# Two graph layers on one core: edge sums for node pairs, a later exp, and products on split operands

## The chip, the cores and the metric

The kernel runs on one core of one Trainium2 chip. The metric is the time of one execution on the device, in microseconds (us); lower is better. TensorE multiplies matrices into PSUM, VectorE (DVE) and ScalarE (ACT) work element by element, GpSimd (POOL) issues the gathers and scatters whose addresses come from a table, SyncE (SP) and ScalarE issue the plain DMAs, and 16 DMA engines move the data between HBM and SBUF.

## The reference, cut to what matters

There are 50,000 nodes with 256 features in fp32 and 25,000 edges (`src`, `dst`); `dst` is drawn with a lean to the low numbers.

```python
h = relu(layernorm(x))
# first block: attention over a node's edges, then a gated unit
s = leaky_relu(bn(concat(h[src], h[dst]) @ W_align.T + b_align))
e = exp(s - segment_max(s, src)[src])
attn = e / (segment_sum(e, src)[src] + 1e-8)
context = elu(segment_sum(attn * bn(h[dst] @ W_att.T + b_att), src))
x = x + gru(context, h)
# second block: two layers of sums over edges with two products each
h = batchnorm(relu(layernorm(x)), g0, b0)
for W1, b1, g, bt, W2, b2 in the two layers:
    agg = segment_sum(h[src], dst, num_segments=n)
    h = relu(batchnorm((h + agg) @ W1 + b1, g, bt))
    h = relu(h @ W2 + b2)
x = x + h
```

## The kernel before

Nodes are worked on in groups of 512, as four tiles of 128 (P = 128, T = 4): NG = 98 groups. Edges are padded to 25,088: ET = 196 tiles of 128, EG = 49 groups of 512. Each phase is a function with a block of its own and code written out for each engine; semaphores order the work inside, and a barrier of all engines stands between phases. `over_all` runs a `step(at)` over the groups, and `at.shift(-2)` in it is the part of the step that works on the group before last, so that parts of different groups stand one after another in an engine's queue. Nothing reorders them: the order in the code is the order on the engine. A ring of 2 or 4 buffers (`at.slot(n)`) lies behind each name.

The phases in order: constants and edge keys; the norm of x (`norm_phase`); a sort of the edges by `src` and by `dst` (`sort_phase`, `sorted_phase`), which scatters each edge's key and its other end to its place in DRAM; weights; the attention (`attend_phase`); the gated unit (`gru_phase`); then for each of two layers the edge sums (`segment_phase`, tag sg), an input half (`gin_in_phase`, gi) and an output half (`gin_out_phase`, go).

The sort goes by the low seven bits of the node's number first and by the rest after. So the edges of nodes n and n + 128 follow one another where n's bit 7 is clear; such nodes are also the same row of two neighbouring tiles.

Edge sums. For a tile of 128 sorted edges GpSimd gathers the 128 rows of the other ends (L1298). TensorE spreads the tile's keys over rows (`sg_keyrow`, L1326), VectorE makes a 128x128 mask of equal keys (`sg_same`, L1372), and TensorE multiplies mask and rows (`sg_total`, L1340), after which every edge's row holds the sum over its node's edges in the tile. ScalarE copies it (L1389) and SP stores it to `raw`. Where a node's edges run on over a tile's end, a short repair follows at the phase's end. `edges.last` says for each node where its last edge stands, or a place out of bounds.

Input half. GpSimd gathers for each tile of nodes the row of `raw` that `last` names (L1897, four per group, rows without an edge skipped), VectorE adds it to the node's own row (L2000), TensorE turns it (L1409) and multiplies (L1912), ScalarE copies (L1957, L1959) and adds the bias (L1947), in the first layer VectorE adds a term by the node's degree (L1981), and takes statistics (L1985, L1987). The result goes to DRAM turned, as `yT`.

Output half. ScalarE applies the norm and relu to `yT` (`go_aT`, L2072), TensorE multiplies in fp32 (`go_prod`, L2096), VectorE adds the bias (`go_lin`, L2111); the first layer's relu is ScalarE's (L2060), the second layer adds x1 on VectorE (L2118). The gated unit already works on split operands: each fp32 matrix is cast to a type that TensorE takes in one pass (the upper part), the rest is the lower part (`split_lower`, L57), and three products stand for one (`split_products`, L64).

Attention. For a group of edges ScalarE copies the four sums out of two PSUM banks (`evacuate`, L489), copies the turned means (`turned`, L496) and does the exp of the elu (`exps`, L500) for the group before last. The second pair of sums on TensorE (L325) goes into the banks that the copies of the first pair empty. VectorE makes the masks of the next group, the mean of this one, then `linear` of the group before last (L421, and the min, L424), then `finish` of the one before that (L431).

## Time and profile before

| | |
|---|---|
| median of three runs | 6101.37 us (6097.55 to 6106.19) |
| the profiled execution | 6101.91 us, its span 6100.2 us |
| busy: PE, DVE, ACT, POOL | 5274.9, 4118.9, 2734.7, 2511.4 us |
| HBM read, written | 672.76 MB, 514.00 MB |

A row of busy times by stretch gives the stretch's bounds, its length, then busy us and (x instructions) of PE, PEld (weight loads), DVE, ACT and POOL, then the mean granted TensorE clock as a share of full speed, the mean busy share of the 16 DMA engines, and GB/s. A row in order of time gives its start, how long the merged instructions took, engine, line, operation, output<-input, and in brackets the idle time ahead of it and who ended it. A row of a group gives line, engine, operation, shapes and count, then busy us and mean ns of one, then the idle time ahead and who ended it. A queue's row gives packets, MB and the time of its packets as a share of the 16 engines' time. An fp32 product is recorded as two instructions. Names carry a prefix for the phase: atd attention, gru gated unit, sg edge sums, gi and go the two halves of a layer, srt the sort.

### The profile page before, as it was taken

How to read it: one execution, taken by the hardware profiler on the slowest of the kernel's cores; microseconds unless marked ns; L12 is line 12 of the kernel's file. 1: busy time of each engine (PE TensorE's matmuls, PEld its weight loads, DVE VectorE, ACT ScalarE, POOL GpSimd, SP SyncE). 2: the span in 40 equal slices, each digit the busy share in tenths (PEclk: the TensorE clock that was granted, in tenths of full speed). 3: DMA queues.
4: the chain of work that ended last, by engine and by line, in shares of the span. 5: the costliest groups of instructions: out<-in, count | busy, mean ns of one | idle time of the engine just before them, and what ended most of it. 6: DMA issues, size and time to landing. Idle time of an engine off the chain costs nothing. (4 is left out here: it accounts for less than half of the span.)

```text
span 6100.2 us, 95980 instructions
## 1 busy us (share of the span) xinstructions
PE 5274.9 (86%) x24458; PEld 4029.4 (66%) x24458; DVE 4118.9 (68%) x11550; ACT 2734.7 (45%) x4672; POOL 2511.4 (41%) x2603
## 2 busy tenths in 40 slices
PE   7998888758879999999999987588879975888798
PEld 6886666547768888888888866344458764444577
DVE  7778999857757777777777752377753322555566
ACT  5663333323435555555555542244446632444333
POOL 2223555534423333333333337577720076777100
PEclk7778999979989999999999988799989987999899
DMA  8992000045544444444444436588879865777899
GB/s 275 327 335 74 1 1 1 1 133 184 182 131 142 140 138 138 138 139 139 138 139 139 140 108 210 174 271 260 252 227 296 258 208 176 238 225 219 289 392 375
DMA packets 902975, 1121.25 MB, mean 184 GB/s; under 512 B 82229, under 2 KB 699107, under 8 KB 902887
## 3 DMA queue, kind: packets, MB, share of 16 engines
q1 hardware_dynamic: 493862, 595.52, 31.1%
q10 hardware_dynamic: 311232, 358.44, 16.8%
q0 software_dynamic: 97792, 166.35, 9.8%
q8 instruction: 26, 0.43, 0.0%
q14 instruction: 63, 0.51, 0.0%
HBM read 672.76 MB, written 514.00 MB: 195 GB/s over the span
## 5 line engine op out<-in xcount | busy, mean ns | idle before, releaser
L1897 POOL DMA_INDIRECT gi_a<-raw,all_dst_last x784 | 841.2, 1073 | 240.1 <-issue 236.8
L1499 POOL TENSOR_TENSOR gru_rstd<-gru_rstd,all_minus_half 128x4 f32<-128x4 f32 x98 | 102.5, 1046 | 1178.8 <-DVE gru_shift L1720 1178.8
L2111 DVE TENSOR_TENSOR go_lin<-go_prod,go_wide 128x512 f32<-128x512 f32 x392 | 271.2, 692 | 378.0 <-PE go_prod L2096 374.6
L2000 DVE SCALAR_TENSOR_TENSOR gi_sum<-gi_a,gi_has,gi_r 128x256 f32<-128x256 f32 x784 | 328.4, 480 | 271.3 <-DMA gi_a<-raw,all_dst_last 260.0
L1490 POOL DMA_INDIRECT gru_c<-context,all_src_last x392 | 452.5, 1154 | 116.2 <-issue 104.9
L1614 ACT ACTIVATE gru_new<-gru_pre,gru_bias 128x512 f32<-128x512 f32 x196 | 142.1, 725 | 758.7 <-DVE gru_pre L1684 758.7
L1409 PEld LDWEIGHTS gi_turn<-all_ident,gi_sum 128*128 128x128 f32 x1568 | 182.3, 147 | 370.4 <-issue 309.7
L2072 ACT ACTIVATE go_aT<-go_yt,all_coef 128x512 f32<-128x512 f32 x392 | 296.4, 803 | 286.3 <-DMA go_yt<-yT 275.3
L1409 PE MATMUL gi_turn<-all_ident,gi_sum 128*128 128x128 f32 x1568 | 225.1, 290 | 224.1 <-DVE gi_sum L2000 223.4
L2096 PE MATMUL go_prod<-all_w2b,go_aT 128*128 128x256 f32 x1568 | 364.6, 387 | 51.3 <-ACT go_aT L2072 51.3
L1340 PE MATMUL sg_total<-sg_msg,sg_same 128*128 128x256 f32 x784 | 255.1, 482 | 144.4 <-DMA sg_msg<-z,all_dst_otherT 70.9
L2096 PEld LDWEIGHTS go_prod<-all_w2b,go_aT 128*128 128x128 f32 x1568 | 291.9, 191 | 124.4 <-ACT go_aT L2072 70.2
L2096 PE MATMUL go_prod<-all_w1b,go_aT 128*128 128x256 f32 x1568 | 350.6, 384 | 26.0 <-ACT go_aT L2072 26.0
L1298 POOL DMA_INDIRECT sg_msg<-z,all_dst_otherT x196 | 186.8, 953 | 433.9 <-issue 429.6
L1912 PE MATMUL gi_prod<-gi_sumT,all_w1a 128*128 128x512 f32 x784 | 362.3, 606 | 0.0
L1912 PE MATMUL gi_prod<-gi_sumT,all_w2a 128*128 128x512 f32 x784 | 360.6, 604 | 0.0
L1372 DVE TENSOR_SCALAR sg_same<-sg_keyrow,sg_keys 128x128 f32<-128x128 f32 x392 | 110.4, 344 | 367.0 <-PE sg_keyrow L1326 367.0
L874 ACT COPY srt_run<-srt_hist 128x392 f32<-128x392 f32 x392 | 186.8, 489 | 381.5 <-PE srt_hist L834 381.5
L2096 PEld LDWEIGHTS go_prod<-all_w1b,go_aT 128*128 128x128 f32 x1568 | 294.4, 191 | 82.6 <-ACT go_aT L2072 34.4
L838 PE MATMUL srt_look<-srt_run,srt_ohlT 128*128 128x392 f32 x784 | 329.5, 502 | 0.0
L1389 ACT COPY sg_out<-sg_total 128x256 f32<-128x256 f32 x392 | 146.0, 372 | 375.2 <-PE sg_total L1340 364.8
L885 POOL DMA_INDIRECT src_sorted<-all_src_pay,srt_place x196 | 188.0, 959 | 289.7 <-DVE all_src_pay L785 244.9
(352 smaller groups left out, 14724.1 us busy)
## 6 DMA issues: line engine op xcount, KB each, us to landing
yT<-gi_y ACTq DMA_DIRECT2D x194, 512.0 KB
go_yt<-yT SPq DMA_DIRECT2D x194, 512.0 KB
raw<-sg_out SPq DMA_DIRECT2D x98, 512.0 KB
nrm_x<-in_x SPq DMA_DIRECT2D x97, 512.0 KB
h<-nrm_h ACTq DMA_DIRECT2D x97, 512.0 KB
hT<-nrm_hT SPq DMA_DIRECT2D x97, 512.0 KB
gru_hT<-hT SPq DMA_DIRECT2D x97, 512.0 KB
gru_x<-in_x SPq DMA_DIRECT2D x97, 512.0 KB
```

Source lines behind the costliest of these rows:

```text
L838: pe.matmul(look[l][:, 0:AC], ohlT[l][s][:, k, :].bitcast(F32), run[l][k % 2][:, :], start=True, stop=True).then_inc(s_look[l], 1)
L874: act.copy(run[l][(k + 1) % 2][:, :], H[l]).then_inc(s_run[l], 1)
L885: pool.indirect_dma_start(edges.sorted, bass.IndirectOffsetOnAxis(ap=place[l][g % 2][:, k:k + 1], axis=0), edges.pay[:, T * g + k, :], Non ...
L1340: pe.matmul(total[k][:, 0:W], same[s][:, k, :], msg[s][:, k, :], start=True, stop=True).then_inc(s_tot, 1)
L1409: ins = pe.transpose(bank[:, k * P:(k + 1) * P], src[:, k, c * P:(c + 1) * P], C.ident[:, :])
L1490: pool.indirect_dma_start(c4[g % 4][:, k, :], None, ctx_dram, bass.IndirectOffsetOnAxis(ap=edges.last[:, n:n + 1], axis=0)).then_inc(s_c[g ...
L1897: pool.indirect_dma_start(a4[at.slot(4)][:, k, :], None, raw, bass.IndirectOffsetOnAxis(ap=edges.last[:, n:n + 1], axis=0), bounds_check=d ...
L1912: ins = pe.matmul(prod[s][o][:, :], w[:, k, o * P:(o + 1) * P], sumT[s][:, k, :], start=k == 0, stop=k == KC - 1)
L2000: dve.scalar_tensor_tensor(out=sum4[s][:, k, :], in0=a4[s][:, k, :], scalar=has[:, bass.ds(T * g + k, 1)], in1=r4[s][:, k, :], op0=ALU.mul ...
L2072: act.activation(aT[s][:, c, :], yt[at.slot(4)][:, c, :], ACT.Relu, bias=coef[:, 1, c:c + 1], scale=coef[:, 0, c:c + 1]).then_inc(s_aT, 1)
L2096: ins = pe.matmul(prod[s][j][:, k, :], aT[s][:, c, (2 * j + k) * P:(2 * j + k + 1) * P], w[:, c, :], start=c == 0, stop=c == KC - 1)
L2111: dve.tensor_tensor(lin[at.slot(2)][:, 2 * j:2 * j + 2, :], prod[at.slot(2)][j][:, :, :], wide[:, :, :], ALU.add).then_inc(s_lin, 1)
```

## The change

1. In the attention ScalarE's exp works on the group three back instead of two, and VectorE's `finish` on the group four back, ahead of `linear` instead of behind it; SP's store of the result follows one group later.
2. The edge sums of both layers are written in rows of 512 for a pair of nodes: two masks and two products per tile of edges, one for each node of the pair. The row of keys that a mask compares with is now the pair's key, the node's number with bit 7 cleared, which the sort carries as a third payload column. `last` names one row per pair.
3. The input halves gather one 512-wide row per pair, two gathers per group instead of four, and add in two wide instructions instead of four.
4. The first layer's output half works on split operands; the second layer's is as it was. ScalarE's relu and store come one group later there.

The diff, cut to its core:

```diff
 def attend_phase, VectorE, step(at):
                     average(at)
+                    if not at.below(4):
+                        finish(at.shift(-4))
                     if not at.below(2):
                         linear(at.shift(-2))
-                    if not at.below(3):
-                        finish(at.shift(-3))
 def attend_phase, ScalarE, step(at):
                     if not at.below(1):
                         turned(at.shift(-1))
-                    if not at.below(2):
-                        exps(at.shift(-2))
+                    if not at.below(3):
+                        exps(at.shift(-3))
 def attend_phase, SyncE, store(at):
-                    if not at.below(4):
-                        store_out(at.shift(-4))
+                    if not at.below(5):
+                        store_out(at.shift(-5))
...
 the edge sums: segment_phase becomes pair_sums_phase
-    W = D + 1 if weighted else D
+    W = 2 * D
-        same = [sp.sb(f"same{s}", [P, T, P]) for s in range(4)]
+        same = [sp.sb(f"same{s}", [P, T, 2, P]) for s in range(4)]
+        ids = [sp.sb(f"ids{s}", [P, 3, T]) for s in range(4)]
 TensorE, key_rows(at)
-                        ins = pe.matmul(keyrow[at.slot(2)][:, k, :], keys[s][:, k:k + 1].to_broadcast([P, P]), C.ident[:, :],
+                        ins = pe.matmul(keyrow[at.slot(2)][:, k, :], ids[s][:, 1, k:k + 1].to_broadcast([P, P]), C.ident[:, :],
                                         start=True, stop=True)
 TensorE, sums(at)
-                        pe.matmul(total[k][:, 0:W], same[s][:, k, :], msg[s][:, k, :], start=True, stop=True).then_inc(s_tot, 1)
+                        for j in range(2):
+                            ins = pe.matmul(total[k][:, j * D:(j + 1) * D], same[s][:, k, j, :], msg[s][:, k, :], start=True, stop=True)
+                        ins.then_inc(s_tot, 1)
 VectorE, masks(at)
+                        for j in range(2):
+                            ins = dve.tensor_scalar(same[s][:, k, j, :], keyrow[at.slot(2)][:, k, :], ids[s][:, 2 * j, k:k + 1], None,
+                                                    ALU.is_equal)
+                        ins.then_inc(s_same, 1)
...
 gin_in_phase, GpSimd and VectorE
-                    for k in range(T):
-                        n = T * g + k
-                        pool.indirect_dma_start(a4[at.slot(4)][:, k, :], None, raw,
+                    for j in range(2):
+                        n = 2 * g + j
+                        pool.indirect_dma_start(a4[at.slot(4)][:, 2 * j:2 * j + 2, :].rearrange("p k c -> p (k c)"), None, raw,
                                                 bass.IndirectOffsetOnAxis(ap=edges.last[:, n:n + 1], axis=0),
...
-                    for k in range(T):
-                        dve.scalar_tensor_tensor(out=sum4[s][:, k, :], in0=a4[s][:, k, :], scalar=has[:, bass.ds(T * g + k, 1)],
-                                                 in1=r4[s][:, k, :], op0=ALU.mult, op1=ALU.add).then_inc(s_sum, 1)
+                    for j in range(2):
+                        dve.scalar_tensor_tensor(out=sum4[s][:, 2 * j:2 * j + 2, :], in0=a4[s][:, 2 * j:2 * j + 2, :],
+                                                 scalar=has[:, bass.ds(2 * g + j, 1)], in1=r4[s][:, 2 * j:2 * j + 2, :],
+                                                 op0=ALU.mult, op1=ALU.add).then_inc(s_sum, 1)
...
 gin_out_phase with split = x1 is None (first layer alone)
+                                if split:
+                                    node = slice((2 * j + k) * P, (2 * j + k + 1) * P)
+                                    ins = split_products(pe, prod[s][j][:, k, :], (a_up[s][:, c, node], a_low[s][:, c, node]),
+                                                         [p[:, c, :] for p in w_parts], c == 0, c == KC - 1)
+                                    continue
...
+                def parts(at):
+                    g, s = at.g, at.slot(2)
+                    dve.wait_ge(s_aT, KC * g + KC)
+                    if not at.below(2):
+                        dve.wait_ge(s_prod, 2 * (g - 1))
+                    dve.tensor_copy(a_up[s][:, :, :], aT[s][:, :, :]).then_inc(s_up, 1)
+                    dve.wait_ge(s_up, g + 1)
+                    split_lower(dve, a_low[s][:, :, :], aT[s][:, :, :], a_up[s][:, :, :]).then_inc(s_low, 1)
...
+                    if not at.below(1):
+                        parts(at.shift(-1))
+                    if not at.below(2):
+                        total(at.shift(-2))
```

ScalarE in the attention, from the start of the phase; rows of before, then of after (atd_low is the exp):

```order
L489 COPY atd_raw<-atd_total 128x257 x8
L496 COPY atd_meanT<-atd_turn 128x512 x2
L489 COPY atd_raw<-atd_total 128x257 x4
L496 COPY atd_meanT<-atd_turn 128x512 x2
L500 ACTIVATE atd_low<-atd_low 128x1024
```

```order
L490 COPY atd_raw<-atd_total 128x257 x8
L497 COPY atd_meanT<-atd_turn 128x512 x2
L490 COPY atd_raw<-atd_total 128x257 x4
L497 COPY atd_meanT<-atd_turn 128x512 x2
L490 COPY atd_raw<-atd_total 128x257 x4
L497 COPY atd_meanT<-atd_turn 128x512 x2
L501 ACTIVATE atd_low<-atd_low 128x1024
```

The first exp stands one group's copies further back, and each later one too.

VectorE in the attention, one step of the loop's lead-in, before and after (atd_out is `finish`, atd_lin and atd_low are `linear`):

```order
L396 TENSOR_SCALAR atd_same<-atd_keyrow,atd_keys,atd_wts 128x128 x4
L404 TENSOR_SCALAR atd_inv<-atd_raw 128x4
L406 RECIPROCAL atd_inv<-atd_inv 128x4
L409 TENSOR_SCALAR atd_mean<-atd_raw,atd_inv 128x256 x4
L411 TENSOR_TENSOR atd_share<-atd_raw,atd_inv 128x4
L421 SCALAR_TENSOR_TENSOR atd_lin<-all_offset,atd_share,atd_prod 128x256 x4
L424 TENSOR_SCALAR atd_low<-atd_lin 128x1024
L431 SCALAR_TENSOR_TENSOR atd_out<-atd_low,atd_lin 128x1024
```

```order
L396 TENSOR_SCALAR atd_same<-atd_keyrow,atd_keys,atd_wts 128x128 x4
L404 TENSOR_SCALAR atd_inv<-atd_raw 128x4
L406 RECIPROCAL atd_inv<-atd_inv 128x4
L409 TENSOR_SCALAR atd_mean<-atd_raw,atd_inv 128x256 x4
L411 TENSOR_TENSOR atd_share<-atd_raw,atd_inv 128x4
L431 SCALAR_TENSOR_TENSOR atd_out<-atd_low,atd_lin 128x1024
L421 SCALAR_TENSOR_TENSOR atd_lin<-all_offset,atd_share,atd_prod 128x256 x4
L424 TENSOR_SCALAR atd_low<-atd_lin 128x1024
```

The same instructions; atd_out now stands ahead of atd_lin and works on a group one further back.

TensorE in the first edge sums, the head of its loop, before and after (ISA and REGISTER_ALU rows are waits and register work):

```order
L148 ISA
L1324 REGISTER_ALU
L1326 MATMUL sg_keyrow<-all_ident,sg_keys 128x128 x4
L1335 ISA
L1337 REGISTER_ALU
L1339 REGISTER_ALU
L1340 MATMUL sg_total<-sg_msg,sg_same 128x256
```

```order
L148 ISA
L598 REGISTER_ALU
L600 MATMUL sg_keyrow<-all_ident,sg_ids 128x128 x4
L609 ISA
L611 REGISTER_ALU
L613 REGISTER_ALU
L615 MATMUL sg_total<-sg_msg,sg_same 128x256 x2
```

The keys' rows are as many as before, and each tile of edges has two products where it had one, behind the same waits.

## Rows read from the trace of the kernel before

**Rows 1.** Busy time by stretch, the phases of the text in their order.

```profile
1287.00:1735.00 448.00, 361.20 (x1972) 308.87 (x1971) 327.80 (x938) 169.23 (x348) 190.47 (x199) 0.97 0.55 174
...
3610.00:3890.00 280.00, 190.25 (x822) 160.21 (x822) 62.93 (x252) 72.99 (x196) 189.32 (x200) 0.80 0.61 186
...
3918.00:4490.00 572.00, 457.13 (x1568) 232.33 (x1568) 437.23 (x888) 259.70 (x392) 431.02 (x388) 0.96 0.81 251
...
4490.00:4866.00 376.00, 354.36 (x1584) 297.86 (x1584) 137.77 (x207) 242.57 (x294) 3.09 (x4) 0.96 0.89 274
...
5136.00:5690.00 554.00, 450.66 (x1568) 235.38 (x1568) 316.12 (x693) 240.18 (x392) 409.84 (x397) 0.94 0.70 218
...
5690.00:6100.00 410.00, 364.59 (x1568) 291.91 (x1568) 255.01 (x294) 148.78 (x196) 0.00 (x0) 0.97 1.04 375
```

**Rows 2.** ScalarE in order of time, one group of the attention phase.

```profile
1499.87 1.06 ACT L500 ACTIVATE atd_low<-atd_low 128x1024 f32<-128x1024 f32 x1 [4.45 <-DVE atd_low L424]
...
1500.84 0.63 ACT L489 COPY atd_raw<-atd_total 128x257 f32<-128x257 f32 x2
...
1502.05 0.81 ACT L489 COPY atd_raw<-atd_total 128x257 f32<-128x257 f32 x2 [0.58 <-PE atd_total L325]
```

**Rows 3.** TensorE in order of time, the same stretch.

```profile
1501.34 1.11 PE L325 MATMUL atd_total<-atd_msg,atd_same 128*128 128x257 f32 x4 [1.37 <-ACT atd_raw L489]
...
1503.15 3.62 PE L341 MATMUL atd_prod<-all_w_att,atd_meanT 128*128 128x256 f32 x16
...
1506.61 1.05 PE L314 MATMUL atd_keyrow<-all_ident,atd_keys 128*128 128x128 f32 x8
...
1507.50 1.03 PE L325 MATMUL atd_total<-atd_msg,atd_same 128*128 128x257 f32 x4
...
1509.91 1.11 PE L325 MATMUL atd_total<-atd_msg,atd_same 128*128 128x257 f32 x4 [1.37 <-ACT atd_raw L489]
```

**Rows 4.** Groups of instructions in the first edge sums.

```profile
L1298 POOL DMA_INDIRECT sg_msg<-h,all_dst_otherT x196 | 185.4, 946 | 74.5 <-issue 56.1 <-POOLq L95 15.1 <-PE sg_total L1340 3.4
```

**Rows 5.** Groups of instructions in the first layer's input half.

```profile
L1897 POOL DMA_INDIRECT gi_a<-raw,all_dst_last x392 | 435.9, 1112 | 120.1 <-issue 118.6 <-POOL gi_a L1888 0.9 <-DVE gi_sum L2000 0.6
...
L1981 DVE SCALAR_TENSOR_TENSOR gi_y<-gi_deg,all_lift,gi_lin 128x512 f32<-128x512 f32 x196 | 140.4, 746 | 16.8 <-ACT gi_lin L1947 16.1
...
L1985 DVE BATCH_NORM_STATS2 gi_stats_now<-gi_y 128x6 f32<-128x512 f32 x194 | 124.0, 681 | 0.0
...
L1987 DVE COPY gi_stats<-gi_stats_now 128x12 f32 x88 | 15.3, 174 | 12.5
```

**Rows 6.** DMA queues between 3920 and 4480 us.

```profile
q10 hardware_dynamic: 25978, 50.10, 23.3%
...
q0 software_dynamic: 18621, 17.51, 12.0%
```

**Rows 7.** Groups of instructions in the sort.

```profile
L885 POOL DMA_INDIRECT src_sorted<-all_src_pay,srt_place x196 | 188.0, 959 | 289.7 <-DVE all_src_pay L785 244.9 <-issue 44.8
```

**Rows 8.** TensorE in order of time, second layer's input half.

```profile
5501.22 1.04 PE L1409 MATMUL gi_turn<-all_ident,gi_sum 128*128 128x128 f32 x8
...
5505.61 1.09 PE L1409 MATMUL gi_turn<-all_ident,gi_sum 128*128 128x128 f32 x8
```

**Rows 9.** Groups of instructions, whole span and windows around the shapes named.

```profile
L2096 PE MATMUL go_prod<-all_w1b,go_aT 128*128 128x256 f32 x1568 | 350.6, 384 | 26.0 <-ACT go_aT L2072 26.0
...
L2111 DVE TENSOR_TENSOR go_lin<-go_prod,go_wide 128x512 f32<-128x512 f32 x392 | 271.2, 692 | 378.0 <-PE go_prod L2096 374.6
...
L716 DVE CAST srt_term_up<-all_terms 128x392 fp32r<-128x392 f32 x2 | 0.7, 355 | 0.0
...
L57 DVE TENSOR_TENSOR gru_h_low<-gru_hT,gru_h_up 128x1024 fp32r<-128x1024 f32 x98 | 120.1, 1226 | 233.0 <-ACT gru_h_up L1587 233.0
```

**Rows 10.** TensorE in order of time, the gated unit's phase.

```profile
2503.04 0.40 PE L64 MATMUL gru_r<-gru_c_low,all_w_ih_upper 128*128 128x512 f32 x1
...
2503.28 0.40 PE L64 MATMUL gru_z<-gru_h_up,all_w_hh_upper 128*128 128x512 f32 x1
```

## What the change should do, forecast before it ran

> **What bounds the kernel now.** I read the busy times by stretch first, cut where the phases begin and end, because the phases run one after another with a barrier between them: each has its own limit, and the shares of the whole span tell little [rows 1]. The six stretches that the change touches are the attention phase (448 us), the first edge sums (280), the first layer's input half (572) and output half (376), and the second layer's input half (554); the second edge sums are like the first. The second output half (410 us) is not touched and serves as a yardstick of what the DMA engines can do. The reader should see in each row which engine is nearly full, and where none is.
>
> In the attention phase none is full: TensorE is busy 361 of 448 us, VectorE 328. There I read the order of time. A group takes 8.57 us (second pair of sums at 1501.34 and again at 1509.91), and in it TensorE starts the first pair of sums at 1507.50 and the second pair only at 1509.91 [rows 3]. The second pair needs a PSUM bank that ScalarE empties, and ScalarE stands at the exp, for which it had waited 4.45 us on VectorE's min [rows 2]. So a loop runs through three engines: product, min, exp, copy, sum, product.
>
> In the edge sums GpSimd is the pace: a gather is 0.946 us and about 0.3 us of issue behind it [rows 4], and four make 5.0 us per group of 512 edges. In both input halves it is GpSimd again: 1.112 + 0.31 us in the first (120.1 us of idle over 392 gathers) [rows 5], and in the second 409.84 us for 397 of them, 1.03 us, with the same idle [rows 1]; at four per group of 512 nodes that is 5.65 and 5.36 us; TensorE is busy only 457 of 572 and 451 of 554 us [rows 1]. In the first output half TensorE is the pace: 350.6 us for 98 groups, 3.58 each [rows 9], of a stretch of 376 [rows 1].
>
> **Attention, exp one group later.** In its step g ScalarE now does the exp of group g-3, whose min VectorE finished in its step g-1, so the 4.45 us wait and the 1.06 us of exp no longer stand ahead of the first copy. What is late next: the second pair needs the first pair's copy, which begins 0.71 us after the product that it reads (1501.34 to 1502.05) and releases the next product 0.50 us after its own start (1500.84 to 1501.34) [rows 2, 3]. So the pair-to-pair gap falls from 2.41 to 1.21 us, and the group from 8.57 to 7.37. VectorE's work stays 328/49 = 6.7 us [rows 1]; its finish now stands ahead of the linear part, reads an exp that is a group old, and waits for nothing. SP stores the result a group later out of four slots. The ceiling is 49 x 1.20 = 59 us; with 0.7 us between VectorE and TensorE some of it comes back, and the first and last groups have no such loop, so I take 1.0 us a group: **-49** (bounds -59 and 0, the last if the loop closes elsewhere).
>
> **Edge sums for both nodes, twice.** Per group GpSimd's four gathers stay (5.0 us). TensorE gets eight 128x256 products (16 records) in place of four. Such a burst of 16 takes 3.46 us from its start to the next instruction's (1503.15 to 1506.61), the key rows 0.89 us (1506.61 to 1507.50) [rows 3]: 4.35 us, under 5.0. VectorE's masks of a group are made while the sums of the group before run, so TensorE has no new wait. VectorE's 63 us, nearly all masks, and ScalarE's 73 us of copies at most double, to 126 and 146 of 280 us [rows 1]. The store grows from 0.5 to 1 MB a group. The DMA engines' busy share is 0.61 of 280 us, 3.5 us a group, of which about half is the store; rows of 2 KB cost 80 ns each (23.3% of 560 us of 16 engines over 25978 packets) [rows 6], 512 x 80 / 16 = 2.6 us, so 1.7 + 2.6 = 4.3 us. Everything is hidden beneath GpSimd, but three things now stand within 0.7 us of each other. If it all hides, the price is the longer last group and the wider repair of the rows cut at a tile's end (about 3 us); if a tenth leaks, 5 us more. I take 8 each: **+16** (bounds +6 and +50).
>
> **One gather per pair, both input halves.** Four gathers per group become two. Does a gather with twice the bytes cost GpSimd more? The scatter of 12-byte rows takes 0.959 us [rows 7] and the gather of 1 KB rows 0.946 [rows 4], both of 128 rows: the cost goes by rows, so two are 2.8 us a group and GpSimd is out. What ends last next:
> TensorE, back to back where it had caught up: turns start at 5501.22 and 5505.61, 4.39 us a group, products included [rows 8].
> VectorE, in the first layer: two wide sums instead of four narrow ones at about 0.70, two lifts at 0.746, two statistics at 0.681 and a copy of 0.174: 4.4 us at most [rows 5]. In the second layer without the lifts, 2.9.
> DMA engines, in the first layer: 0.81 of 572 us = 463 us now [rows 1]. The indices that the reference draws name 17,475 nodes with an edge in 13,899 pairs, so 17,475 rows of 1 KB become 13,899 of 2 KB. The gathers now take 12.0% of 560 us = 67 us [rows 6], 61 ns a row; at 80 to 122 ns a row (the price of a 2 KB row, or twice that of a 1 KB row) they take 70 to 106. That makes 466 to 502 us, 4.75 to 5.1 us a group at a share of 1; the second output half reaches a share of 1.04 [rows 1], so 4.6 to 4.9. In the second layer 0.70 x 554 = 388 us, with the same addition 391 to 427, 4.0 to 4.35 a group, under TensorE.
> I take 4.8 for the first (5.65 now; 98 x 0.85 = **-83**; bounds 4.4 and 5.2: -122 and -44) and 4.5 for the second (98 x 0.86 = **-84**; bounds 4.4 and 4.9: -94 and -45).
>
> **First output half on split operands.** TensorE: 24 single-pass products of 256 columns in place of 8 fp32 ones (16 records). In the gated unit's phase a single-pass product of 512 columns, load and all, starts 0.24 us after the one before [rows 10]; an fp32 record of 256 columns takes 3.46/16 = 0.22 us and one of 128 columns 0.89/8 = 0.11 [rows 3]. The single-pass product of 512 thus costs what an fp32 record of 256 costs, and one of 256 is nearest to the record of 128: 0.11 to 0.14 us, 2.7 to 3.3 us a group (the bound above is 0.22, 5.2 us). VectorE becomes the pace: lin 2 x 0.692, lower part 1.226, and a cast of 128x1024. The cast of 392 columns took 0.355 us [rows 9], which is 0.93 for 1024 if it all goes by columns and 0.7 if some 0.15 of it is fixed, as a copy of 12 columns in 0.174 [rows 5] suggests; I take 0.75, and 1.226, the two-source pass, as the bound above. Sum 3.36, with the wait between cast and lower part 3.45 us; the bound above is 3.9. ScalarE: 243/98 = 2.5 us [rows 1]. Against 3.58 now: -0.13 a group, -13, and 4 us more at the ends for the weights' parts and the deeper pipeline. **-8** (bounds -25 and +38).
>
> **Small things.** Keys, payload and pair table add some ten VectorE instructions of 0.2 to 0.5 us in the setup, and the scatters' payload 4 bytes; **+3**.
>
> Sum: -49 +16 -83 -84 -8 +3 = -205. The profiled execution took 6101.9 us itself (span 6100.2) and lies 0.5 us from the median of the three runs, 6101.4, so no correction: **5897 us**.
>
> **Rivals.**
> The first input half reaches TensorE's pace, since packets get shorter as the engines fill: 4.45 us instead of 4.8, -34, 5863 us. For it: the second output half moves 375 GB/s over 410 us, the first input half 251 [rows 1]; its 157 MB at 375 are 418 us, less than TensorE's 98 x 4.39 = 430. Against it: the shares, of which only 1.04 was ever seen. A page bears on it: the Trainium skill (DMA: Bandwidth & Descriptors, section Where 436 GB/s comes from) puts the HBM side of a core at about 358 GB/s, by which the estimate for those 157 MB is 437 us, 4.46 a group and 5864 us in all. The trace passes that figure in one phase and does not show it as a limit here.
> DMA-bound input halves. Both stay at their DMA sums without the last few per cent (5.2 and 4.9 us a group): +39 +39, 5975 us. For it: the share of 0.81 already; against it: 1.04 is reached elsewhere. It decides from 4.8 us a group on.
> A gather costs by its bytes. Two gathers of 2 x 1.112 + 0.3 are 5.05 us, in the second layer 4.74: +25 +24, 5946 us. Against it stand the 12-byte scatters.
> The exp's move doesn't do what it says: the loop closes through VectorE, which now does finish before linear, and the group stays near 8.5: 5946 us.
> The cast runs at the two-source speed, or single-pass products of 256 columns start no closer than 0.16 us: the first output half at 3.9 us a group instead of 3.45, 5941 us.
> The other side: the edge sums' bursts run at TensorE's lower clock. The granted clock there is 0.80 on the mean of 1.2 and 2.4 GHz, with TensorE busy 190 of 280 us, while at 354 of 376 us it is 0.96 [rows 1]. At half clock a group needs 2 x 4.35 = 8.7 us, and both phases cost 2 x 49 x 3.7 = 363 us: 6276 us with the rest as forecast. It decides from 7.1 us a group on. Against it: more work between the idle gaps goes with the higher clock in every row.
>
> **How the numbers follow.** Forecast 0.57 (own range 5845 to 5950), TensorE's pace 0.14, DMA-bound 0.11, by bytes 0.04, exp 0.07, cast or loads 0.05, low clock 0.02. The range 5835 to 5985 takes in the first six. A measurement of this kernel can tell about 0.2% (12 us) from no change; faster by more: 0.97, within: 0.01, slower: 0.02.
>
> **What would show it.** Attention: no wait of ScalarE ahead of its exp, groups of 7.4 us. Edge sums: first to last gather still 245 us, TensorE at a clock above 0.9. Input halves: GpSimd idle half the time, TensorE's turns 4.4 to 4.8 us apart, the DMA share near 1 in the first. First output half: VectorE without a gap, the cast near 0.75 us. I am wrong if the edge sums lengthen by over 30 us each, or if the input halves stay above 5.2 us a group.

## The result, and the profile after

The changed kernel takes **5824.2 us** (median of four runs, 5821.0 to 5828.5) against 6103.8 us for the kernel before on the same chip: ratio 0.954, 95% interval 0.953 to 0.956. The forecast was 5897 with a range of 5835 to 5985: the direction was right, but the gain of 280 us is larger than the 205 forecast, and the time lies 11 us below the lower end of the range.

The profiled execution spans 5823.8 us, 276.4 less than before. Busy time by stretch, the stretches of [rows 1] in their order, with bounds where the phases begin and end now:

```profile
1295.00:1690.00 395.00, 361.87 (x1970) 305.13 (x1969) 326.42 (x938) 174.38 (x348) 205.82 (x199) 0.97 0.62 197
3560.00:3840.00 280.00, 241.50 (x1214) 207.65 (x1214) 112.42 (x448) 115.25 (x197) 187.37 (x198) 0.94 0.84 279
3876.00:4358.00 482.00, 440.29 (x1568) 224.38 (x1568) 413.64 (x692) 257.77 (x392) 211.55 (x193) 0.98 0.94 320
4358.00:4695.00 337.00, 311.35 (x2394) 297.59 (x2395) 302.87 (x416) 247.13 (x298) 10.06 (x11) 0.95 0.93 308
4964.00:5414.00 450.00, 424.36 (x1568) 231.73 (x1568) 297.12 (x498) 238.39 (x392) 202.13 (x201) 0.97 0.87 291
5414.00:5824.00 410.00, 364.63 (x1568) 291.94 (x1568) 255.06 (x294) 148.76 (x196) 0.00 (x0) 0.97 1.04 375
```

The attention is 53 us shorter with nearly the same busy times, the input halves 90 and 104, the first output half 39 by these bounds; the stretch of the edge sums has the same length, with TensorE busy 241 us in place of 190; the second output half, not touched, reads the same. Measured from one instruction's first start to its last (or to the next phase's first), which is sharper than bounds set by hand:

| part | before | after | difference | forecast |
|---|---|---|---|---|
| attention, first to last product of sums | 406.8 | 350.9 | -55.9 | -49 |
| two edge sums, first gather to the next half's first copy | 303.4 + 290.2 | 310.3 + 297.9 | +14.6 | +16 |
| first input half, first to last copy of turned rows | 547.8 | 457.5 | -90.3 | -83 |
| second input half, the same | 520.0 | 416.5 | -103.5 | -84 |
| first output half, first relu to the next phase's first gather | 359.3 | 310.8 | -48.5 | -8 |
| from the norm's last turn to the attention | 803.7 | 803.6 | -0.1 | +3 |
| the norm of x, not touched | 456.6 | 463.2 | +6.6 | 0 |

The rest of the span, gated unit and second output half included, gave +0.7. The norm of x took 457 to 467 us in the fourteen profiled executions of this study, whatever the kernel, so its 6.6 us are no effect of the change.

### The profile page after: what moved, and what is told of

Read it like the earlier page. It is cut to its first block and busy times, and to the rows that moved or that the text cites. A ratio compares the mean times of both kernels' runs of the same rounds, so it can differ in the third digit from the quotient of the medians.

```text
span 5823.8 us, 98093 instructions
## 1 busy us (share of the span) xinstructions
PE 5291.3 (91%) x26028; PEld 4108.9 (71%) x26028; DVE 4338.7 (74%) x11755; ACT 2820.9 (48%) x4672; POOL 2120.2 (36%) x2211
## 5 line engine op out<-in xcount | busy, mean ns | idle before, releaser
L1898 POOL DMA_INDIRECT gi_a<-raw,all_dst_last x392 | 413.5, 1055 | 451.2 <-DVE gi_sum L2004 384.0
L1491 POOL DMA_INDIRECT gru_c<-context,all_src_last x392 | 472.5, 1205 | 116.4 <-issue 105.2
L2085 ACT ACTIVATE go_aT<-go_yt,all_coef 128x512 f32<-128x512 f32 x392 | 296.5, 804 | 287.4 <-DMA go_yt<-yT 273.0
L647 DVE TENSOR_SCALAR sg_same<-sg_keyrow,sg_ids 128x128 f32<-128x128 f32 x784 | 211.6, 343 | 276.5 <-PE sg_keyrow L600 273.9
L615 PE MATMUL sg_total<-sg_msg,sg_same 128*128 128x256 f32 x1568 | 368.8, 389 | 50.3 <-DMA sg_msg<-z,all_dst_otherT 21.3
L664 ACT COPY sg_out<-sg_total 128x512 f32<-128x512 f32 x392 | 229.4, 585 | 294.6 <-PE sg_total L615 294.6
L615 PEld LDWEIGHTS sg_total<-sg_msg,sg_same 128*128 128x128 f32 x1568 | 293.9, 192 | 104.0 <-issue 52.4
L1986 DVE BATCH_NORM_STATS2 gi_stats_now<-gi_y 128x6 f32<-128x512 f32 x392 | 260.5, 686 | 102.4 <-ACT gi_y L1948 97.7
L2004 DVE SCALAR_TENSOR_TENSOR gi_sum<-gi_a,gi_has,gi_r 128x512 f32<-128x512 f32 x392 | 277.1, 749 | 72.2 <-issue 40.6
L57 DVE TENSOR_TENSOR gru_h_low<-gru_hT,gru_h_up 128x1024 fp32r<-128x1024 f32 x98 | 120.2, 1226 | 233.0 <-ACT gru_h_up L1588 233.0
```

Of the source, the lines that this page charges most:

```text
L615: ins = pe.matmul(total[k][:, j * D:(j + 1) * D], same[s][:, k, j, :], msg[s][:, k, :], start=True, stop=True)
L647: ins = dve.tensor_scalar(same[s][:, k, j, :], keyrow[at.slot(2)][:, k, :], ids[s][:, 2 * j, k:k + 1], None, ALU.is_equal)
L664: act.copy(out[s][:, k, :], total[k][:, :]).then_inc(s_out, 1)
L1491: pool.indirect_dma_start(c4[g % 4][:, k, :], None, ctx_dram, bass.IndirectOffsetOnAxis(ap=edges.last[:, n:n + 1], axis=0)).then_inc(s_c[g ...
L1898: pool.indirect_dma_start(a4[at.slot(4)][:, 2 * j:2 * j + 2, :].rearrange("p k c -> p (k c)"), None, raw, bass.IndirectOffsetOnAxis(ap=edg ...
L1986: dve.bn_stats(stats_now[at.slot(2)][:, o, :], y[s][:, o, 0:n]).then_inc(s_mean, 1)
```

## The theory and its rivals

The largest miss is the first output half: 48 us where 8 were forecast. VectorE in order of time in the first output half, after (start, length of the merged instructions, engine, line, operation):

```profile
4499.39 0.68 DVE L2139 CAST go_a_up<-go_aT 128x1024 fp32r<-128x1024 f32 x1
4500.11 1.23 DVE L57 TENSOR_TENSOR go_a_low<-go_aT,go_a_up 128x1024 fp32r<-128x1024 f32 x1
4501.25 1.28 DVE L2149 TENSOR_TENSOR go_lin<-go_prod,go_wide 128x512 f32<-128x512 f32 x2
4502.45 0.69 DVE L2139 CAST go_a_up<-go_aT 128x1024 fp32r<-128x1024 f32 x1
```

Read the starts, not the lengths. The lower part is recorded at 1.23 us, and the next instruction starts 1.14 after it; the two adds fill 1.20 us, though each is recorded at 0.68. Cast to cast is 3.06 us, with nothing between. So the theory: **VectorE paces this phase at the distance of its starts, and my sum of recorded lengths was 0.39 us a group too long.** TensorE's products stand 0.12 us apart:

```profile
4503.00 0.28 PE L64 MATMUL go_prod<-go_w_up,go_a_up 128*128 128x256 f32 x1
4503.12 0.28 PE L64 MATMUL go_prod<-go_w_up,go_a_low 128*128 128x256 f32 x1
```

24 x 0.12 = 2.88 us, and 0.18 more where the burst begins: also 3.06, so the first rival is that TensorE paces it. (Two expectations below call the 0.18 us a change of bank. The trace has it once a group, around the first product, though a group's products fill two banks; its cause is not shown.) The second rival is that this gain, or that of another phase, was not its own edit's but came with the others.

For the input halves the theory is that TensorE holds the second at 4.3 us a group; for the first (4.72 us) VectorE, the DMA engines and the round through the engines were open.

## Experiments

All runs are compared with the kernel before on their own chip (medians 6099 to 6103 us); "the changed kernel" is the 5824 us above.

**One edit at a time** (no diff: the functions of the change, put into the kernel before one group at a time).

> The kernel before with the attention edit alone (exp three groups back on ScalarE, finish ahead of linear on VectorE, the result's store a group later). Theory: the edits stand in phases of their own and add up. In the changed kernel the attention phase's products of sums run from 1300.0 to 1650.9 us, 350.9 us in place of 406.8, so this edit is worth 56 us: 6048 us, with groups of 7.32 us on TensorE. Rival one, my forecast's size (1.0 us a group): 49 us, 6055. Rival two: the gain needs something the other edits bring, and alone the group stays near 8.5 us: 6100 to 6104.

6036.1 us, ratio 0.9895 (0.9877 to 0.9914). In the profile the attention took 348.5 us, -58.3. The run lies 12 us under the theory's figure; its interval (-52 to -75 us) just holds it. The alternative of no gain is out; so, by little, are the 49 us of my forecast, which the phase's own 58.3 says more clearly.

> The changed kernel with the attention phase and the output half of before: sums for both nodes of a pair and one gather per pair alone. Theory (the phases add up): both edge sums +15 together, the first input half -90, the second -104, the rest 0 to +1: -178, so 5926 us. Rival one, the sizes of my forecast (+16 -83 -84 +3): -148, 5956 us. Rival two: the second input half fell by more than forecast only because the phase ahead of it ended earlier or in another way; then it stays above 4.4 us a group here and the total above 5935.

5929.4 us, ratio 0.9717 (0.9701 to 0.9733); input halves 456.2 and 416.4 us, as in the changed kernel. The forecast's sizes (5956 us) and the second rival (above 5935) are out.

> The kernel before with the split operands in the first output half alone. Theory: this phase's group falls from 3.56 to 3.06 us by itself, -48 us in all: 6056 us. Rival, the size of my forecast (3.45 us a group): -8, 6096 us, and the rest of the gain in the changed kernel would be owed to the other edits.

6061.6 us, ratio 0.9931 (0.9915 to 0.9948). From the first to the last relu of the result the phase takes 296.5 us alone and 296.4 in the changed kernel, before 343.9: -47.4. The rival of a forecast-sized gain (6096 us) is out. The norm of x was 7.5 us longer in this profile, which is most of what the total lacks. The three differences, -66 -173 -41, add up to -280; the change gave -280. Each of them is known to some 11 us only, so the sum agrees better than it had to. The lengths of the phases say it more sharply: alone and together, the attention takes 348.5 and 350.9 us, the first input half 456.2 and 457.5, the second 416.4 and 416.5, the output half 296.5 and 296.4. **The phases are independent, so each term stands for itself.**

**What paces the first output half.** The cast done twice:

```diff
                     dve.tensor_copy(a_up[s][:, :, :], aT[s][:, :, :]).then_inc(s_up, 1)
+                    dve.wait_ge(s_up, 2 * g + 1)
+                    dve.tensor_copy(a_up[s][:, :, :], aT[s][:, :, :]).then_inc(s_up, 1)
...
```

> The changed kernel with the cast of the upper part done twice in the first output half (same values). Theory: VectorE paces that phase, since its instructions' starts fill the group: two adds 0.60 apart, the lower part 1.14, the cast 0.72, together 3.06 us. A second cast adds 0.72: group 3.78, 98 x 0.72 = +70, 5894 us. Rival: TensorE paces it (24 products at 0.12 us and 0.18 of change of bank, 3.06 us) and VectorE has some tenths to spare; then the second cast adds at most 0.5 a group, less than +49, under 5873 us.

5893.3 us, ratio 0.9655 (0.9639 to 0.9671). VectorE in order of time:

```profile
4502.84 0.68 DVE L2139 CAST go_a_up<-go_aT 128x1024 fp32r<-128x1024 f32 x1
4503.56 0.69 DVE L2141 CAST go_a_up<-go_aT 128x1024 fp32r<-128x1024 f32 x1
4504.29 1.23 DVE L57 TENSOR_TENSOR go_a_low<-go_aT,go_a_up 128x1024 fp32r<-128x1024 f32 x1
4505.43 1.28 DVE L2151 TENSOR_TENSOR go_lin<-go_prod,go_wide 128x512 f32<-128x512 f32 x2
4506.63 0.68 DVE L2139 CAST go_a_up<-go_aT 128x1024 fp32r<-128x1024 f32 x1
```

The group is 3.79 us, the phase 366.4 instead of 296.4: +70.0, the theory's number. VectorE has nothing to spare: the rival had allowed 49 at most.

Then TensorE relieved, `for n, (w, m) in enumerate(((wu, mu), (wl, mu)))` in place of the three products:

> The changed kernel, first output half without one of the three single-pass products (lower activations by upper weights; the part itself is still made): 16 products in place of 24 per group. Theory: VectorE paces at 3.06 us a group, TensorE's 24 x 0.12 = 2.88 lie under it; taking 0.96 us from TensorE changes nothing or gives back the change of bank at most: within 5 us of 5824. Rival: TensorE is the pace; then the group falls by up to 0.7 us, -60, to about 5765 us.

5817.0 us (ratio 0.9532, 0.9516 to 0.9548); the phase 295.4 us, 1 less. (The total is 7 us under the changed kernel's, 2 more than the theory allowed; the kernel before ran 3 us lower on this chip, and the two intervals overlap.) The groups of TensorE's first product, of the changed kernel and of this one (count, busy us, mean ns, idle ahead and who ended it):

```profile
L64 PE MATMUL go_prod<-go_w_up,go_a_up 128*128 128x256 f32 x784 | 231.8, 296 | 28.8 <-DVE go_a_low L57 28.8
```

```profile
L64 PE MATMUL go_prod<-go_w_up,go_a_up 128*128 128x256 f32 x783 | 202.6, 296 | 84.7 <-DVE go_a_low L57 84.7
```

Most of what TensorE saved it spends waiting for VectorE's lower part. Between 4400 and 4650 us, away from the phase's ends, that wait is 0.0 us in the changed kernel and 73.1 here, of some 79 us saved. So in the changed kernel both engines are without a gap, and only these two runs tell them apart: time added to VectorE lengthens the phase, time taken from TensorE does not shorten it. The rival is out. The other way round, the cast moved to GpSimd:

```diff
+            @block.gpsimd
+                def upper(at):
...
+                    pool.tensor_copy(a_up[s][:, :, :], aT[s][:, :, :]).then_inc(s_up, 1)
```

> The changed kernel with the cast of the upper part on GpSimd, which is idle in the first output half. Theory: VectorE falls to 2.34 us and TensorE, 2.88 to 3.06 us, becomes the pace: 0 to -17 us, 5807 to 5824. Rival: the cast is slow on GpSimd (a memset of the same 1024 columns takes 0.95 us there), the chain from cast to lower part to products grows or the two engines hinder each other: over 3.06 us a group, if the cast takes 4 us +92 us, 5916.

5835.1 us (ratio 0.9562, 0.9546 to 0.9578); the phase 308.8 us, 12.4 longer, 3.18 us a group. My theory (0 to -17 us) missed, and the rival's longer chain is what shows. Two rows of this phase, from 4400 to 4660 us:

```profile
L57 DVE TENSOR_TENSOR go_a_low<-go_aT,go_a_up 128x1024 fp32r<-128x1024 f32 x82 | 100.4, 1225 | 62.2 <-POOL go_a_up L2133 62.2
...
L2133 POOL CAST go_a_up<-go_aT 128x1024 fp32r<-128x1024 f32 x82 | 85.7, 1045 | 175.9 <-ACT go_aT L2085 175.9
```

The cast takes 1.05 us on GpSimd, 0.68 on VectorE, and one more engine stands in the round from relu to product. VectorE waits 0.76 us a group for it, as much as it was spared. The Trainium skill (Perfetto Trace Analysis, Optimizing Scalar/DVE Operations) warns of moving work between these two, since they share a port. This run is no test of that for the lower part, which overlaps a cast for 0.9 us in the whole phase; the 52 of 196 adds that overlap one for over 0.2 us are recorded at 0.680 us, those free of it at 0.684. What shows is the longer chain.

**What paces the input halves.** Half the products left out (only the first 128 features are multiplied):

> The changed kernel, both input halves with the products of the first 128 features alone (half the contraction left out): TensorE's group falls by 1.72 us, from 4.31 to 2.6. Theory: in the second layer TensorE was the pace at 4.29, so the group falls to what ends next, the DMA engines at 0.87 to 0.9 of it: 3.8 to 4.0 us, -29 to -48 us; in the first layer VectorE and the DMA engines hold it at 4.5 to 4.72: 0 to -20. Together 5755 to 5795 us. Rival: the second half was also held by the DMA engines; then it stays above 4.2 us a group and the total above 5810. Rival for the first: TensorE with its waits was the pace there; then its group falls below 4.4 us.

5719.7 us (ratio 0.9371, 0.9355 to 0.9386), below the theory's 5755 to 5795. The two input halves (bounds, then as in the table by stretch):

```profile
3880.00:4270.00 390.00, 259.37 (x1020) 139.26 (x1021) 345.19 (x587) 223.66 (x338) 201.98 (x171) 0.94 1.00 342
4930.00:5300.00 370.00, 278.77 (x1163) 150.24 (x1162) 281.12 (x484) 223.53 (x384) 216.14 (x202) 0.94 0.98 349
```

The second half goes from 4.29 to 3.49 us a group (416.5 to 339.0), then with the DMA engines at 0.98: TensorE was its pace, and the DMA engines allow more than the 3.8 to 4.0 us that I had put. The first goes from 4.72 to 4.57 only, with the DMA engines at 1.00. The changed kernel in a stretch inside the second half says the same: TensorE is busy every microsecond of 405.

```profile
4985.00:5390.00 405.00, 405.00 (x1505) 220.51 (x1504) 278.33 (x470) 228.52 (x376) 186.19 (x185) 1.00 0.90 304
```

Fewer bytes alone: `deg` and its copy in DRAM as bf16.

> The changed kernel with the degrees of the first input half stored and loaded as bf16 (exact for these small counts): 128 KB a group in place of 256, of 1.55 MB in all. Theory: the DMA engines pace that half at 4.72 us a group; 8% fewer bytes, the same number of packets: 4.45 to 4.6 us, -12 to -26 us, 5798 to 5812. Rival: VectorE paces it, its instructions' starts filling 4.5 us of the group; then the group stays at 4.65 to 4.72, 0 to -7 us.

5821.3 us (ratio 0.9541, 0.9525 to 0.9556); the first half 456.1 us, where the changed kernel had 457.5 and four others with this half unchanged 455.5 to 456.9. No effect, as the rival said: the DMA engines, at a share of 0.94, were not the pace.

Four gathers a group again, each of the two issued a second time into a buffer that nobody reads:

```diff
-                    for j in range(2):
+                    for j, to in ((0, a4), (0, again), (1, a4), (1, again)):
```

> The changed kernel, both input halves, with each gather of a pair's sums issued a second time into a buffer that nobody reads: four gathers of 2 KB rows a group, as many instructions as before the change. Theory: GpSimd pays by rows, about 1.0 to 1.1 + 0.31 us an instruction whatever its bytes, and takes the pace back: 5.25 to 5.65 us a group, +90 to +100 us in the second layer and +60 to +90 in the first, 5975 to 6015 us. Rival: it was the count of rows or bytes on the DMA engines that held the halves before; with twice the gathered bytes now they would need 0.28 MB more a group at some 340 GB/s, 5.5 us in the first layer but only 4.5 to 4.8 in the second: 5824 + 75 + 35, about 5935.

6009.8 us (ratio 0.9855, 0.9837 to 0.9873), in the theory's range; the rival's 5935 is out. Both halves stand at 5.42 to 5.44 us a group (527.5 and 525.6 us). The gathers between 3900 and 4420 us:

```profile
L1899 POOL DMA_INDIRECT gi_again<-raw,all_dst_last x186 | 198.8, 1069 | 56.7 <-issue 56.7
L1899 POOL DMA_INDIRECT gi_a<-raw,all_dst_last x185 | 193.7, 1047 | 56.4 <-issue 56.4
```

4 x (1.06 + 0.30) = 5.44 us, and ahead of these gathers GpSimd waited for nothing that the profile shows. The first half would not decide it alone, for there the DMA engines are at a share of 1.00 in this run; in the second they are at 0.88. GpSimd goes by instructions of 128 rows: 1.06 us with 2 KB rows, 1.03 to 1.11 with 1 KB [rows 1, 5]. It held both halves before the change, and the gain is the two gathers that went, down to what came next.

VectorE relieved: the small copy of the statistics done by ScalarE, a step later.

```diff
-                    dve.tensor_copy(stats[:, :, bass.ds(g, 1), :].rearrange("p c g n -> p (c g n)"), ...
+                def collect(at):
+                    act.wait_ge(s_mean, KC * at.g + KC)
+                    act.copy(stats[:, :, bass.ds(at.g, 1), :].rearrange("p c g n -> p c (g n)"), ...
```

> The changed kernel with the small copy of the statistics (12 columns) on ScalarE instead of VectorE in both input halves. Theory: VectorE holds the first layer's half: starts 1.33 + 1.33 + 1.42 + 0.33 us and 0.2 of waits make the group; without the copy and the wait for the statistics ahead of it 0.3 to 0.4 us go, down to TensorE's 4.31 to 4.4: -25 to -35 us there, nothing in the second layer, where TensorE holds 4.29: 5790 to 5800 us. Rival: the first half is held by landings (the DMA engines' share is 0.94) or by the round of sum, turn, copy and product, and stays at 4.7: 5819 to 5829.

5807.1 us (ratio 0.9518, 0.9501 to 0.9534), -17; the first half 440.9 us, 4.54 a group, the second as it was. That is more than the rival's nothing and less than the theory's -25 to -35: VectorE's queue held the first half, and something else stood close behind. One group in the changed kernel:

```profile
4105.46 1.41 DVE L2004 SCALAR_TENSOR_TENSOR gi_sum<-gi_a,gi_has,gi_r 128x512 f32<-128x512 f32 x2 [0.65 <-issue]
4106.80 1.41 DVE L1982 SCALAR_TENSOR_TENSOR gi_y<-gi_deg,all_lift,gi_lin 128x512 f32<-128x512 f32 x2
4108.12 1.28 DVE L1986 BATCH_NORM_STATS2 gi_stats_now<-gi_y 128x6 f32<-128x512 f32 x2
4109.54 0.17 DVE L1988 COPY gi_stats<-gi_stats_now 128x12 f32 x1
4109.97 0.75 DVE L2004 SCALAR_TENSOR_TENSOR gi_sum<-gi_a,gi_has,gi_r 128x512 f32<-128x512 f32 x1 [0.26 <-issue]
```

4.51 us from sum to sum: the copy is recorded at 0.17 us, but it begins 0.22 us after the place where a third statistic would start, for it needs their results, and it costs 0.4 with that. After it VectorE stands for 0.26 us more, for nothing that the profile shows. The waits of VectorE ahead of its sums, between 3885 and 4335 us, in the changed kernel and in this run:

```profile
L2004 DVE SCALAR_TENSOR_TENSOR gi_sum<-gi_a,gi_has,gi_r 128x512 f32<-128x512 f32 x188 | 133.0, 749 | 27.5 <-issue 23.4 <-DMA gi_r<-h 1.9
```

```profile
L2010 DVE SCALAR_TENSOR_TENSOR gi_sum<-gi_a,gi_has,gi_r 128x512 f32<-128x512 f32 x190 | 133.4, 744 | 25.3 <-DMA gi_r<-h 24.2 <-issue 0.7
```

The unexplained wait has gone with the copy, and a wait of the same size for the landing of the nodes' own rows has come; the wait for ScalarE's bias add grew from 18 us to 30, the last groups left out. So about 0.65 us a group (0.22 + 0.17 + 0.26) left VectorE's queue, and 0.17 left the pace. VectorE was not full in the changed kernel: it was busy 392 of these 450 us, and TensorE 425. What this run shows is that the copy and the waits around it were part of the pace, not that VectorE's work alone set it.

**A better version.** On top of that run, the second input half on split operands, one group deeper: ScalarE writes the upper part straight from PSUM, VectorE subtracts it from PSUM.

```diff
-                            act.copy(sumT[s][:, c, :], turn[s][c][:, :]).then_inc(s_turned, 1)
+                        act.copy(up[s][:, c, :], turn[s][c][:, :]).then_inc(s_turned, 1)
...
+                        split_lower(dve, low[s][:, c, :], turn[s][c][:, :], up[s][:, c, :]).then_inc(s_low, 1)
...
-                            ins = pe.matmul(prod[s][o][:, :], w[:, k, o * P:(o + 1) * P], sumT[s][:, k, :],
+                            ins = split_products(pe, prod[s][o][:, :], [p[:, k, o * P:(o + 1) * P] for p in w_parts],
+                                                 (up[s][:, k, :], low[s][:, k, :]), k == 0, k == KC - 1)
```

> As the run with the statistics' copy on ScalarE, and the second layer's input half on split operands: ScalarE writes the upper part straight from PSUM, VectorE the lower part from PSUM and that (2 x 0.6 us), TensorE does 12 single-pass products of 512 columns at 0.234 us in place of 4 fp32 ones of 0.86, one group further back. Theory: TensorE falls from 4.31 to 3.68 us, VectorE rises to some 3.9, the DMA engines allow 3.5 (seen with half the products): 3.9 to 4.0 us a group, -28 to -38 us against the run without it: 5755 to 5770 us. Rival: the lower part reads PSUM and waits for ScalarE's copy, VectorE gets past 4.3 us a group, and nothing is won or some 20 us lost: 5790 to 5815.

5752.0 us (ratio 0.9427, 0.9410 to 0.9443). VectorE and a stretch of this half:

```profile
5105.34 1.40 DVE L2213 SCALAR_TENSOR_TENSOR gi_sum<-gi_a,gi_has,gi_r 128x512 f32<-128x512 f32 x2
5106.65 1.28 DVE L57 TENSOR_TENSOR gi_low<-gi_turn,gi_up 128x512 fp32r<-128x512 f32 x2
5107.85 1.27 DVE L2188 BATCH_NORM_STATS2 gi_stats_now<-gi_y 128x6 f32<-128x512 f32 x2
5109.04 1.40 DVE L2213 SCALAR_TENSOR_TENSOR gi_sum<-gi_a,gi_has,gi_r 128x512 f32<-128x512 f32 x2
```

```profile
4960.00:5320.00 360.00, 356.90 (x1919) 299.14 (x1920) 354.93 (x574) 224.12 (x476) 193.17 (x192) 0.99 1.01 349
```

That is 3 us under the theory's 5755 to 5770. The half goes at 3.7 us a group, with TensorE, VectorE and the DMA engines all at the full. Adding up VectorE's starts beforehand (1.31 + 1.20 + 1.19 = 3.70) would have given it; my 3.9 was again too much.

Last, the short degrees on top of it:

> As the run with the second input half on split operands, and the degrees as bf16 besides, now that VectorE has room in the first input half (4.54 us a group, VectorE's starts some 3.9 of it, the DMA engines' share 0.96). Theory: landings hold that half now; 8% fewer bytes bring it to 4.35 to 4.45: -9 to -19 us, 5733 to 5743. Rival: it is the round from sum to turn to copy to product that costs the last 0.2 us over TensorE's 4.31; then nothing changes: 5749 to 5755.

5732.0 us (ratio 0.9396, 0.9380 to 0.9412). The first input half falls from 438.0 to 426.3 us, 4.40 a group: the bytes that bought nothing while VectorE's queue was the pace buy 12 us of this half once it is not (the two runs before, with the same code in this half, lie 2.9 us apart). VectorE's wait for the nodes' own rows, 24.2 and 19.5 us in those two, is down to 5.3:

```profile
L2010 DVE SCALAR_TENSOR_TENSOR gi_sum<-gi_a,gi_has,gi_r 128x512 f32<-128x512 f32 x188 | 131.5, 740 | 5.3 <-DMA gi_r<-h 5.3
```

In this stretch, 3885 to 4300 us, TensorE is busy 411 of 415 us, so it is now close to its own 4.31 us a group. This is the best version, 92 us under the changed kernel.

## Why the prediction was too cautious, point by point

Between the forecast gain of 205 us and the measured 280 lie 75: 40 of them in the first output half, 20 in the second input half, 7 each in the first input half and the attention.

**First output half: the step that failed.** I summed VectorE's recorded durations: "lin 2 x 0.692, lower part 1.226", a cast of 0.75, and 0.09 for a wait: 3.45 us, so -8. The runs show 3.06 and -48. The cast was nearly right (0.72 to the next start). The two adds occupy 1.20 us and not 1.38, the lower part 1.14 and not 1.23, and the wait is inside the 0.72. The adding of lengths is the step that failed; that VectorE would be the pace was right. I had used starts for TensorE (3.46 us for a burst) and lengths for VectorE in the same sum. A row of before had it: VectorE in the attention, four masks merged, each recorded at 0.40 us:

```profile
1501.03 1.36 DVE L396 TENSOR_SCALAR atd_same<-atd_keyrow,atd_keys,atd_wts 128x128 f32<-128x128 f32 x4
```

(1.36 - 0.40) / 3 is 0.32 us from start to start. The Trainium skill says it too (Perfetto Trace Analysis, Optimizing Scalar/DVE Operations): the profiled duration of such an instruction holds a half of its fixed cost that overlaps with the next one, some 60 ns on SBUF and 125 on PSUM. The traces show 80 to 90 ns for both: the lower part reads SBUF, adds and masks read PSUM. The bounds (-25 to +38) came from the same lengths, so the range could not hold it. TensorE was sized rightly at its low end, 0.12 us a product out of 0.11 to 0.14.

**Second input half: mis-sized.** TensorE "back to back", 4.39 us, was read from one group [rows 8], in which the products took 3.51 us to the next turn, by this row of before:

```profile
5502.10 3.60 PE L1912 MATMUL gi_prod<-gi_sumT,all_w2a 128*128 128x512 f32 x8
```

In the changed kernel turns and products fill 0.87 + 3.44 = 4.31:

```profile
5201.12 1.04 PE L1424 MATMUL gi_turn<-all_ident,gi_sum 128*128 128x128 f32 x8
5201.99 3.60 PE L1913 MATMUL gi_prod<-gi_sumT,all_w2a 128*128 128x512 f32 x8
5205.43 1.04 PE L1424 MATMUL gi_turn<-all_ident,gi_sum 128*128 128x128 f32 x8
```

I then took 4.5 for caution about DMA sums of 4.0 to 4.35. Measured 4.29 and DMA engines that allow 3.49: that caution cost 20 us.

**First input half: nearly the right number for the wrong reason.** Forecast 4.8 by the DMA engines, measured 4.72. But the halved degrees changed nothing there, and taking the copy from VectorE did. Landings stood second: 4.40 once both are relieved. The sum for VectorE, "4.4 us at most", left out that the copy waits for the statistics, that VectorE stands 0.26 us behind it, and 0.19 us a group of waiting for ScalarE's bias add. The 157 MB of the first rival were a little too many: the changed half moved 154 (320 GB/s over 482 us). The Trainium skill's figure of about 358 GB/s for a core (DMA: Bandwidth & Descriptors, Where 436 GB/s comes from) is no limit in these traces: the second output half moves 375 over 410 us. The input halves stayed below it, at 342 and 349 with half the products.

**Attention: right, and a little more.** The group is 7.32 us, where the forecast's ceiling gave 7.37, and TensorE is now without a gap:

```profile
1503.48 2.27 PE L325 MATMUL atd_total<-atd_msg,atd_same 128*128 128x257 f32 x8
1505.59 1.03 PE L1424 MATMUL atd_turn<-all_ident,atd_mean 128*128 128x128 f32 x8
1506.46 3.62 PE L341 MATMUL atd_prod<-all_w_att,atd_meanT 128*128 128x256 f32 x16
1509.91 1.05 PE L314 MATMUL atd_keyrow<-all_ident,atd_keys 128*128 128x128 f32 x8
1510.80 2.26 PE L325 MATMUL atd_total<-atd_msg,atd_same 128*128 128x257 f32 x8
```

All four sums run in one burst, where TensorE stood for 1.37 us ahead of the second pair before [rows 3], and ScalarE does its exp without a wait. I had held 0.2 us a group back.

**Edge sums: right.** First to last gather is 243.8 us, 243.9 before: GpSimd's pace as before, so what the phases gained in length lies behind the last gather; how it divides between the last group and the wider repair was not separated. The rival of the low clock is out: with TensorE busy 241 of 280 us the granted clock is 0.94 of full speed, where it was 0.80 at 190 [rows 1]; more time at the higher of its two levels, not less. (Its 6276 us were added wrongly: 5897 + 363 are 6260.) The rivals of gathers priced by bytes and of a slow cast or slow products fell with the four gathers, the cast done twice and the 0.12 us between products; that of an exp whose move does nothing fell with the 7.32 us group, that of DMA-bound halves with 4.72 and 4.29. The rival nearest the truth was TensorE's pace in the first input half (5863 us), and it too was 39 us high.

## What to carry to other kernels

A phase's pace is the distance between starts, for every engine: a recorded duration is near it only where the next instruction needs the result, and then something comes on top. When a pace-setter is removed, size each next engine by its own burst, and do not add caution a second time in each phase: attention and both input halves each held a little back here, and these errors had one sign. An edit that does nothing today (fewer bytes) is worth trying again after the engine ahead of it is relieved. A small instruction that needs the results just ahead of it in its queue costs more than its record says.

## What the runs showed of the hardware that I had not expected

- Independent VectorE instructions of 512 fp32 columns start 0.60 us apart and are recorded at 0.68; of 1024 columns, 1.14 at 1.23. Where the next needs the result, time comes on top of the record instead: 0.04 us behind a cast (0.68, next start 0.72), 0.14 behind a statistic (0.68, the copy's start 0.82).
- A single-pass product of 256 columns, with its own weights each time, starts 0.12 us after the one before.
- An indirect gather of 128 rows costs GpSimd 0.95 to 1.1 us and 0.30 between two; 2 KB rows cost what 1 KB rows do.
- A cast of 128x1024 from fp32 to the one-pass type takes 0.68 us on VectorE and 1.05 on GpSimd; a subtraction of the same size 1.23 on VectorE.
- Left open: with the cast on GpSimd, how much of the 12 us is its longer duration and how much the longer round was not separated, and whether the two engines would hinder each other where cast and lower part overlap was not seen.
- Left open: what VectorE stands for in the 0.26 us behind the statistics' copy.
